# Softmax attention: the values block of a step placed ahead of its second score pair

### What does this kernel compute?

```python
scores = jnp.einsum('bqhd,bkhd->bhqk', q, k) / jnp.sqrt(jnp.float32(Dh))
attn = jax.nn.softmax(scores, axis=-1)
ctx = jnp.einsum('bhqk,bkhd->bqhd', attn, v).reshape(B, S, D)
```

### What does the change do?

The order of TensorE's program within a step is maximum, score, maximum, score, small work (transpose or fold), values of the step before. Afterwards it is maximum, score, maximum, values of the step before, score, small work. The waits and the other engines' programs stay as they are, apart from the slot order, which does not change either since the values block is not in the ring.

```diff
     for t in range(H * STEPS):
         m = maxima[t]
-        STEP_ORDER.append(m[0:1] + [("sc", t, 0)] + m[1:2] + [("sc", t, 1)] + m[2:] + small[t])
+        STEP_ORDER.append(m[0:1] + [("sc", t, 0)] + m[1:2] + ([("pv", t - 1)] if t else [])
+                          + [("sc", t, 1)] + m[2:] + small[t])
...
-                DO = {"max": maximum, "sc": scores, "turn": turn, "fold": fold_tiles}
+                DO = {"max": maximum, "sc": scores, "turn": turn, "fold": fold_tiles, "pv": values}
...
-                for t, items in enumerate(STEP_ORDER):
+                for items in STEP_ORDER:
                     for kind, *where in items:
                         DO[kind](*where)
-                    if t:
-                        values(t - 1)
                 values(H * STEPS - 1)
```

### Where does the old version spend its time?

The page is one execution under the profiler, slowest core; times in us unless marked ns, Lnnn a source line. Parts: engine busy times, 40 slices in busy tenths (PEclk is TensorE's granted clock), DMA queues, the critical chain, the costliest instruction groups (busy, mean ns, idle before and its releaser), DMA issues. The chain is left out here.

```text
span 2000.9 us, 52402 instructions; the slowest of 8 cores (1983.2 to 2000.9 us)
## 1 busy us (share of the span) xinstructions
PE 1668.8 (83%) x22684; PEld 1240.3 (62%) x22684; DVE 1555.8 (78%) x2557; ACT 901.3 (45%) x1402; POOL 400.2 (20%) x354
## 2 busy tenths in 40 slices
PE   6999999999999997687888799994956777777777
PEld 4778777877778786677777677874832222222223
DVE  7988888888887776899999668777765777777727
ACT  5444444444444442322222365451713666666661
POOL 2000000000000000578777434333000000000000
PEclk9999999999999998889999999997966999999988
DMA  4000000000000000200000000000353122222000
GB/s 140 3 5 15 14 14 14 12 14 13 13 6 3 3 3 18 74 1 1 1 1 1 19 1 1 1 1 0 127 131 92 31 34 40 41 40 41 1 1 11
DMA packets 33077, 49.09 MB, mean 25 GB/s; under 512 B 6712, under 2 KB 24768, under 8 KB 31296
## 3 DMA queue, kind: packets, MB, share of 16 engines
q1 hardware_dynamic: 32560, 44.85, 9.3%
q10 hardware_dynamic: 288, 0.89, 0.2%
HBM read 33.13 MB, written 12.32 MB: 23 GB/s over the span
## 5 line engine op out<-in xcount | busy, mean ns | idle before, releaser
L1980 DVE TENSOR_REDUCE soft_pm<-soft_ring 128x1 f32<-128x1024 f32 x256 | 300.8, 1220 | 123.8 <-PE soft_ring L2034 123.6
L1969 ACT ACTIVATE soft_pk<-soft_ring 128x1024 f32<-128x1024 f32 x256 | 260.2, 1027 | 185.1 <-PE soft_ring L2044 184.0
L538 ACT ACTIVATE tay_pk<-tay_sc 128x1024 f32<-128x1024 f32 x64 | 65.7, 1026 | 272.3 <-PE tay_ob L110 270.7
L2044 PE MATMUL soft_ring<-soft_q,soft_k 50*128 50x512 f32 x384 | 84.3, 445 | 72.5 <-DVE soft_pm L1980 63.1
L2070 PE MATMUL soft_acc<-soft_pk,x_V 128*32 128x512 f32 x1024 | 140.1, 618 | 3.3 <-ACT soft_u L1963 1.5
L530 ACT ACTIVATE tay_qaT<-tay_ring 128x512 f32<-128x512 f32 x128 | 74.8, 601 | 103.6 <-PE tay_ring L613 103.6
L2044 PEld LDWEIGHTS soft_ring<-soft_q,soft_k 50*128 50x128 f32 x384 | 35.2, 185 | 118.8 <-DVE soft_pm L1980 109.6
L101 PE MATMUL ffn_y<-f_wdT_high,ffn_hqT_high 128*128 128x256 f32 x192 | 67.1, 349 | 47.6 <-DVE ffn_hqT_rest L1028 47.0
L356 DVE TENSOR_TENSOR tay_qbT_own_rest<-tay_qbT,tay_qbT_own_high 32x512 fp32r<-32x512 f32 x128 | 87.4, 683 | 17.5 <-ACT tay_qbT_own_high L517 16.0
L746 POOL TENSOR_TENSOR tay_piece<-tay_piece,tay_inv 128x256 f32<-128x256 f32 (+1 forms) x18 | 11.0, 610 | 419.1 <-DVE tay_inv L742 419.1
L2034 PEld LDWEIGHTS soft_ring<-soft_k,soft_q 48*128 48x128 f32 x384 | 38.2, 196 | 88.8 <-issue 55.6
(11 more groups left out here) (462 smaller groups left out, 5167.1 us busy)
## 6 DMA issues: line engine op xcount, KB each, us to landing
soft_k<-k SPq DMA_DIRECT2D x72, 128.0 KB, 3.9
k<-pj_parts SPq DMA_DIRECT2D x16, 512.0 KB, 3.5
x_X<-in_x SPq DMA_DIRECT2D x3, 1024.0 KB, 14.9
soft_q<-q SPq DMA_DIRECT2D x93, 32.0 KB, 3.6
quantized<-tay_piece SPq DMA_DIRECT2D x18, 128.0 KB, 1.8
ffn_quant<-quantized SPq DMA_DIRECT2D x6, 384.0 KB, 7.6
x_k<-k SPq DMA_DIRECT2D x18, 128.0 KB, 3.9
x_we<-in_We SPq DMA_DIRECT2D x2, 1024.0 KB
```

What stands on the lines that cost most here:

```text
L538: act.activation(pk[:, half, :, :], sc[:, :, :], ACT.Square, bias=1.0).then_inc(squared, 1)
L1969: act.activation(pk[:, t % 2, 2 * half:2 * half + 2, :], ring[:, SLOT["sc", t, half], :, :], ACT.Exp).then_inc(exp_done, 1)
L1980: dve.tensor_reduce(pm[h % 2][:, qt, kb:kb + 1], ring[:, SLOT["max", h, qt, kb], :, :], axis=AX.XY, op=ALU.max).then_inc(max_done, 1)
L2044: last = pe.matmul(to[:, r, :], kst[h % SLOTS][rows, key:key + P], qst[h % SLOTS][rows, :], start=True, stop=True)
```

### How fast was the old version?

| | |
|---|---|
| time, median of 3 runs | 2008.65 us (2004.41 to 2087.63) |
| the profiled execution | 2002.66 us, span 2000.9 us on the slowest core |
| spans of the 8 cores in it | 1983.2 to 2000.9 us |
| values blocks, first to last start | 1519.2 to 1930.2 us |
| granted TensorE clock, 1550 to 1900 us | 1.00 |
| in 1850 to 1900 us: PE, DVE, ACT busy | 37.17, 37.33, 31.95 of 50 us |
| one head late in the stage, 1856.12 to 1882.68 us | 26.56 us |

### What was predicted before the run?

The prediction took a loop of waits, with no engine busy throughout, as the bound. Heads gaining 17 us less a loss near 7 in the last 11 steps gave 10 us net: 1998 us, range 1988 to 2011.

### Did it help?

Change in run time: +1.4%.

The changed kernel took 2030.39 us (median of 4 runs, 2027.0 to 2041.26) against 2006.53 us before in the same session: a ratio of 1.0137, 95% interval 1.0084 to 1.0189. The prediction was 1998 us, with 2011 as its upper end.

What follows compares the result with a forecast made beforehand.

Steps and rivals of the forecast that it cites:

- The new loop of an ordinary step: Ordinary steps: with values ahead of the second score pair, the exponential's path closes the loop at 3.04 us against 3.25.
- The delay of the values block at a head's end: Once a head, values wait for the accumulator copy behind the step's first exponential; they and the score pair come 1.1 us late.
- The steps without maxima: Last 11 steps: values fall in series with the exponential, about 2.6 us a step against 1.86 at ScalarE's pace.
- 1.5 more at one head's end: Last 11 steps: one boundary between heads adds 1.5 us on top of the steps of about 2.6 us.
- a loss near 7 us: Last 11 steps: total forecast loss from the slower steps and the one boundary, near 7 us.
- net gain of 10 us: Whole kernel: 17 us gained over the heads less near 7 us lost in the last 11 steps.
- 17 were forecast: Heads with maxima: each goes from 26.56 to 25.4 us, a gain of 1.15, over 14.6 heads 17 us.
- The step that failed: Whole sum: durations read from the profile before the change were used for the new order, with no term for the clock.
- The time given for the slower side, 2028 us: Slower case: ordinary steps stay at 3.25 us, so 15 boundaries (0.8 each) and the tail are pure loss.
- The gain of the ordinary steps: Ordinary steps: about 0.2 us gained in each, as the values fill TensorE's wait before the second score pair.

### Why was the prediction wrong?

The change made the kernel slower, by 1.4%, because the waits which it puts into TensorE's program let that engine's clock fall from 2.4 to 1.2 GHz again and again: at a head's end 0.65 and 0.90 us with 0.5 us of work between them, and waits in front of the values blocks of the last 11 steps, which have no maxima. With filler matmuls in front of the values block, in the step at each head's end and in the last steps, the clock was 1.00 in the heads; the same order then took 0.9957 of the time before, and the stage from the first to the last values block 399.2 us (median of the cores) against 434.5 without the filler and 409.6 before the change. So the clock costs 434.5 - 399.2 = 35.3 us, and without that cost the change would have gained 10.4 us in the stage.

- The new loop of an ordinary step (score pair, exponential, maximum pair, values, score pair) was put at 3.04 us against 3.25: it held. In ordinary steps the values blocks stand 3.04 to 3.05 us apart where the clock is full, and it is the exponential that ends the wait in front of the maximum pair.
- The delay of the values block at a head's end, where it waits for the copy of the accumulator, was put at 1.1 us: it held. The step took 4.02 us, 0.98 above an ordinary one. As a wait it costs 14 x 0.98, about 14 us, at the heads' ends ahead of the last steps, and the forecast had that in its sum.
- The steps without maxima were put at 2.6 us each in place of 1.86, with 1.5 more at one head's end, and a loss near 7 us in all. These terms were right but added up wrongly: 11 x 0.74 + 1.5 is 9.6. At full clock a step took 2.61 us, and the loss was 9.3: 33.6 us from the start of the last reduction to that of the last values block with the filler, 24.3 before. In the changed kernel it was 41.8 us (medians of the cores), since behind the wait of 2.29 us at the last head's end most steps ran at 1.2 GHz, 3.78 us each. The clock's part is 8 us.
- At full clock the forecast's net gain of 10 us would have come out, as 10.4, but partly by luck: the heads gained about 20 us with the filler (385.3 to 365.2 us, medians of the cores) where 17 were forecast, and the last steps lost the 9.3 where 7 were.
- The step that failed is one that the sum took for granted: every duration in it came from rows in which the granted clock was 1.00, and they were kept for the new order, so the clock stood in the sum at nothing. At a head's end TensorE waits 0.65 us, works 0.5 and waits 0.90; on core 7 the clock then fell at 11 of the 14 heads' ends ahead of the last steps. There values blocks took up to 1.9 us in place of 1.06, and one to three steps 3.5 to 4.75 us in place of 3.04. That is the other 27 of the 35 us. One of the terms, the wait at the head's end, was thus named and sized as a wait, but not followed to what it does to the engine that waits.
- The time given for the slower side, 2028 us, came close to the 2030 measured, but by a mechanism that did not occur: it let the ordinary steps stay at 3.25 us.

The Trainium skill, on its page "TensorE: Matmul & The Clock Gate", in the section "A second HAM failure mode: psum-queue depth-cycling", describes another kernel, which cycles through PSUM banks and in which "the PE micro-idles between MM groups frequently enough that HAM oscillates" (HAM is the page's name for what gates TensorE's clock). Read that way, the clock would swing here too. The trace of the changed kernel agrees: the clock's mean on core 7 is 0.90 in the heads, where no single wait is longer than 0.91 us, and 1.00 with the second wait at a head's end filled. Short waits alone do not do it, though: the kernel before waited about 0.85 us in every ordinary step, and its clock stayed at 1.00.

With the values put back behind the score pair in the one step at a head's end, the kernel took 0.9901 of the time before; with the last 11 steps alone put back, 1.0055; with both, 0.9828 (interval 0.9756 to 0.9899). The gain of the ordinary steps was real and larger than the forecast's, as the step at a head's end then costs nothing: the head's end and its successor took 5.92 us together, against 2 x 3.04.

What stays open is how much idling in front of a block is too much. Before the change TensorE waited 0.85 us in every step and held 2.4 GHz; with the head's end put back, a wait of 0.46 us left the clock at full nearly always, yet it fell behind two of 14 such waits on core 7.

### What carries over to other kernels?

Moving a block within an in-order queue changes which wait stands in front of it, and in the rare steps (ends of heads, the last steps) it may be another one than in the steady state: move it only where the steady state's argument holds, which here meant two conditions on the step and turned 1.4% slower into 1.7% faster (interval 1.0 to 2.4%). When a change makes TensorE wait longer in some steps, ask whether its durations in the sum are still those of a full clock. Whether a loss is the wait or the clock can be told apart by filling the wait with matmuls whose result is overwritten: the work behind the wait is released as late as before, and only the clock changes.

### What did the runs show of the hardware that was not expected?

Extra matmuls made the program faster: a score pair repeated three times in one step a head and in each of the last steps, 0.96 us where measured, took the ratio from 1.0137 to 0.9957. And a busy share can hide the loss: TensorE was busy 250 of 300 us at a mean clock of 0.90, while the kernel with the filler was busy 255 us at 1.00 and did more work in them (1988 instructions against 1773 on core 7, some 70 of them filler). Once the clock was down in the steps without maxima, it stayed at 1.2 GHz for seven values blocks in a row (core 5, 1933 to 1957 us), though TensorE was waiting for only about 0.70 us of most steps of 3.78.
